# Expert tiles of 256 entries, the first 40 of them run under the finish and routing of the last batches

**Profile.** One profiled execution on the slowest core, in us unless ns is written; L12 is line 12 of the kernel. 1 busy time (PEld: TensorE's weight loads), 2 busy tenths in 40 slices (PEclk: granted clock), 3 DMA queues, 4 the chain that ended last, 5 costly groups with the idle time before them and its releaser, 6 DMA issues.

```text
span 2182.6 us, 32972 instructions
## 1 busy us (share of the span) xinstructions
PE 1979.8 (91%) x9452; PEld 1042.9 (48%) x9453; DVE 1138.0 (52%) x2348; ACT 922.9 (42%) x1744; POOL 796.8 (37%) x948
## 2 busy tenths in 40 slices
PE   5999999999999999999999532799999999999997
PEld 3344444444444444444444222466666666666664
DVE  5777777678677678777777224122222222222221
ACT  2666666566666566665656410111111112112111
POOL 2223232222444124542324433344444444444443
PEclk7999999999999999999999865899999999999999
DMA  3222222222222222222212003222222322322222
GB/s 91 72 75 83 91 77 81 70 82 78 63 91 83 68 75 75 93 68 89 71 63 73 30 1 97 35 44 45 47 43 44 48 44 43 46 46 43 45 47 34
DMA packets 160043, 135.93 MB, mean 62 GB/s; under 512 B 45928, under 2 KB 151520, under 8 KB 159936
## 3 DMA queue, kind: packets, MB, share of 16 engines
q1 hardware_dynamic: 129120, 98.66, 14.4%
q0 software_dynamic: 30016, 35.55, 10.3%
q10 hardware_dynamic: 800, 0.39, 0.1%
HBM read 48.39 MB, written 34.88 MB: 38 GB/s over the span
## 4 chain that ended last, share of the span: by engine, by line
PE 81%; ACT 6%; DVE 4%; issue 4%; POOL 3%; DMA 1%; SPq 0%; ACTq 0%; DVEq 0%; POOLq 0%
PE s L607 22%; PE s L400 17%; PE misc L400 14%; PE s L622 11%; PE pv L400 10%; PE s L615 3%; ACT prob L762 2%; POOL slots_scratch L1259 2%; PE s L600 1%; PE misc L452 1%; ACT o L660 1%; DVE mx L1046 1%; PE misc L456 1%; ACT qk L691 1%; PE misc L428 1%
## 5 line engine op out<-in xcount | busy, mean ns | idle before, releaser
L1046 DVE TENSOR_REDUCE mx<-s 128x1 f32<-128x512 f32 x1024 | 680.4, 685 | 292.7 <-PE s L400 280.2
L762 ACT ACTIVATE prob<-s 128x512 f32<-128x512 f32 x1024 | 595.9, 601 | 451.2 <-PE s L400 450.0
L400 PE MATMUL s<-stacks 101*128 101x512 bf16 (+1 forms) x2048 | 602.3, 385 | 42.5 <-ACT prob L762 15.8
L1333 POOL DMA_INDIRECT out<-prob,meta x135 | 213.8, 1584 | 413.3 <-DVE prob L1165 396.5
L826 ACT ACTIVATE xc<-s 128x512 f32<-128x512 f32 x135 | 80.6, 597 | 668.7 <-PE s L607 668.7
L400 PEld LDWEIGHTS s<-stacks 101*128 101x128 bf16 (+1 forms) x2048 | 190.0, 100 | 296.1 <-ACT prob L762 87.6
L1172 DVE TENSOR_TENSOR xc<-xc,s 128x512 f32<-128x512 f32 x135 | 92.8, 687 | 453.2 <-PE s L607 453.2
L400 PE MATMUL pv<-prob,vau 128*32 128x512 f32 x2048 | 274.1, 607 | 0.0
L607 PE MATMUL s<-wgs,attc 128*128 x540 | 258.0, 600 | 1.9 <-DVE attc L1158 1.6
L622 PE MATMUL s<-stacks,attc 128*128 x1080 | 255.6, 379 | 0.8 <-ACT attc L660 0.8
L607 PE MATMUL s<-wps,attc 128*128 x540 | 254.1, 593 | 0.0
(11 more groups left out here) (173 smaller groups left out, 1881.5 us busy)
## 6 DMA issues: line engine op xcount, KB each, us to landing
stacks<-parts SPq DMA_DIRECT2D x762, 64.0 KB, 2.6
xin<-in_L_attn_x SPq DMA_DIRECT2D x16, 512.0 KB, 4.2
xres<-in_L_attn_x SPq DMA_DIRECT2D x16, 512.0 KB, 4.0
xn_scratch<-xn SPq DMA_DIRECT2D x16, 512.0 KB, 3.0
out<-xres SPq DMA_DIRECT2D x16, 512.0 KB, 4.1
wgs<-in_L_ffn_wg SPq DMA_DIRECT2D x16, 256.0 KB, 2.7
wps<-in_L_ffn_wp SPq DMA_DIRECT2D x16, 256.0 KB, 2.9
stacks<-in_L_ffn_wo SPq DMA_DIRECT2D x1, 4096.0 KB, 15.4
```

What stands on the lines that cost most here:

```text
L400: return nc.tensor.matmul(o, l, r, start=start, stop=stop)
L762: nc.scalar.activation(prob[:, t % 2, u % GH, :], s2[:, u % 2, :], ACT.Exp).then_inc(exp_done, 1)
L1046: nc.vector.tensor_reduce(mx[:, g % 2, s % TT, s // TT:s // TT + 1], s1[:, s1_bank(g * STEP + s), :], AX_X, ALU.max)\
L1333: nc.gpsimd.indirect_dma_start(out, bass.IndirectOffsetOnAxis(ap=meta[:, r, 0:1], axis=0), ysb[:, r, :], None, compute_op=ALU.add).then_in ...
```

**Old kernel.**

| what | before |
|---|---|
| time, median of 3 runs | 2185.92 us (2183.31 to 2190.34) |
| the profiled execution: its own time, its span | 2184.31 us, 2182.6 us |
| TensorE matmul busy, weight loads | 1979.8 us (91%), 1042.9 us |
| VectorE, ScalarE, GpSimd busy | 1138.0, 922.9, 796.8 us |
| mean granted TensorE clock, DMA | 0.959 of full speed, 62 GB/s |
| chain that ended last | PE 81%, ACT 6%, DVE 4%, issue 4%, POOL 3%, DMA 1% |
| transfer of wo, 4096 KB | 15.4 us |
| expert adds (indirect DMA, line 1333) | 135, 1584 ns each on GpSimd |

**Computes.**

```python
x = x + attention(layernorm(x), Wq, bq, Wk, bk, Wv, bv, Wo)        # x: (16, 512, 256) float32, 16 heads of 16
# attention: softmax(q k^T / 4) v, with scores[0, last] and scores[last, 0] set to -1e9
n = layernorm(x)
scores = (n @ router_w.T + router_b) / max(temperature, 0.1)         # 8 experts
gates = sinkhorn(scores, 3)                                          # over each batch: rows and columns by turns
topv, topi = top_k(gates, 2); topv = topv / (sum(topv) + 1e-8)
g = relu(n @ wg[e]); p = n @ wp[e]                                   # wg, wp: (8, 256, 512)
out_e = (g * p) @ wo[e]                                              # wo: (8, 512, 256)
return x + (n + sum over the two chosen experts of topv * out_e)
```

**Patch.** Tiles have 256 entries (71 instead of 135). The tokens now stream as 256 columns through the array and the weights of wg and wp are what is loaded into it, so the hidden rows come out turned already and their four transposes fall away. wo has a buffer of its own, loaded in pieces during the batches; wg and wp are no longer kept in SBUF: each tile's expert (1 MB) is loaded into a ring of four by SyncE. Routing has four groups (of 4 batches each). After group 2 (batches 8 to 11) a table of the full tiles of batches 0 to 11 is made, and 40 tiles of it are placed at 12 units each from unit 1059 (35 units into body 16) on, between the jobs that finish batches 14 and 15 and the steps of the last group, whose start moves by 26 units. A second table covers the other 31 tiles. Entries are scattered one or two units at a time instead of all in one go.

```diff
-ROUTE_GROUPS = [(0, 4, 3), (4, 4, 3), (8, 4, 3), (12, 3, 1), (15, 1, 1)]
+ROUTE_GROUPS = [(0, 4, 3), (4, 4, 3), (8, 4, 2), (12, 4, 3)]
...
+EXPERTS, TOP, TILE = 8, 2, 256
+ENTRIES = TOP * BATCHES * 512
+TILES = (ENTRIES + EXPERTS * (TILE - 1)) // TILE
+EARLY = 40
...
+MOE_UNIT = UNITS_A_BATCH * BATCHES + 35
+PIECES = 12
+LATE = 26
...
+def moe_at(u):
+
+    i, k = divmod(u - MOE_UNIT, PIECES)
+    return (i, k) if 0 <= i < EARLY else None
...
-        wgs = sb("wgs", [P, NE * KT, FF], F32)
-        wps = sb("wps", [P, NE * KT, FF], F32)
+        wup = sb("wup", [P, RING, 2, KT, FF], F32)
+        wos = sb("wos", [P, NE * FT, E], F32)
... (TensorE)
+            def turn_in(i, r, rounds):
+                pe.wait_ge(tin_loaded[r % RING], 16 * HT * (uses(r, rounds) + 1))
+                wait(pe, tinT_read, i)
+                for k in range(KT):
+                    for h in range(HT):
+                        last = nc.tensor.transpose(psum_t[:, k, h * P:(h + 1) * P], tin[:, r % RING, h, k * P:(k + 1) * P],
+                                                   ident[:, :])
+                last.then_inc(tinT_full, 1)
+            def up(i, r, which, half, part):
+                o, full, read = ((psum_g, g_full, g_read), (psum_p, p_full, h_set))[which]
+                if part == 0:
+                    wait(pe, read, 2 * i + half - 1)
+                for k in range(KT):
+                    last = nc.tensor.matmul(o[half][:, part * TILE:(part + 1) * TILE],
+                                            wup[:, r % RING, which, k, (2 * half + part) * P:(2 * half + part + 1) * P],
+                                            tinT[:, r % 2, k, :], start=k == 0, stop=k == KT - 1)
+            def down(i, r, expert, part):
+                h = part // 2
+                if part == 0:
+                    pe.wait_ge(h_set, 2 * i + 2)
+                    wait(pe, y_read, i)
+                for f in range(part % 2 * 2, part % 2 * 2 + 2):
+                    last = nc.tensor.matmul(psum_y[:, h, :], hid[:, r % 2, f, h * P:(h + 1) * P],
+                                            wos[:, bass.ds(expert * FT + f, 1), :], start=f == 0, stop=f == FT - 1)
+            def early(u):
+                if u == MOE_UNIT - 3:
+                    pe.wait_ge(s1_read, B * UNITS)
+                    turn_in(0, 0, 0)
...
+                if k < 4 or k >= 8:
+                    up(i, r, k % 4 // 2, k // 8, k % 2)
+                else:
+                    if k == 4:
+                        turn_in(i + 1, r + 1, rounds)
+                    if i > 0:
+                        down(i - 1, r - 1, experts[i - 1], k - 4)
-            def turn_hidden(i):
-                for f in range(FT):
-                    last = nc.tensor.transpose(tile_hT[:, f * P:(f + 1) * P], hsb[:, f * P:(f + 1) * P], ident[:, :])
... (GpSimd)
+                if k == 8:
+                    if i > 0:
+                        add(i - 1, i - 1, 0)
...
+                    gather(i + AHEAD + 1, (i + AHEAD + 1) % METAS, (i + AHEAD + 1) // METAS,
+                           xn_d[0:EARLY_BATCHES * N, :] if i + AHEAD + 1 < EARLY else xn_d)
+                    scatter_some(2)
+                elif k == 11:
+                    if i > 0:
+                        add(i - 1, i - 1, 1)
+                    scatter_some(1)
+            def add(i, r, h):
+                r %= METAS
+                wait_apart(pool, y_read, i + 1)
+                wait_apart(pool, y_added, 16 * (HT * i + h))
+                nc.gpsimd.indirect_dma_start(out, bass.IndirectOffsetOnAxis(ap=meta[:, r, h, 0:1], axis=0),
+                                             ysb[:, r % RING, h, :], None, compute_op=ALU.add).then_inc(y_added, 16)
-                    if at % 4 == 2 or b >= B:
-                        for c, t in to_scatter[:1 if b < B else None]:
-                            scatter(c, t)
+                    if at % (4 if b < ROUTED_EARLY else 2) == 0 and UNITS * b + at < MOE_UNIT:
+                        scatter_some(1)
... (SyncE)
+            def load_up(i, r):
+                wait_apart(sp, p_full, 2 * (i - (RING - 1)))
+                expert = sp.value_load(tabu[0:1, 0, bass.ds(i, 1)], min_val=0, max_val=NE - 1)
+                for which, w in enumerate((wg, wp)):
+                    sp.dma_start(wup[:, r % RING, which, :, :],
+                                 w.rearrange("n (k p) f -> p (n k) f", p=P)[:, bass.ds(expert * KT, KT), :])\
+                        .then_inc(up_loaded[r % RING], 16)
```

More of the change, by code:

```diff
@@ L86, in route_places @@
     for n, (first, count, gap) in enumerate(ROUTE_GROUPS):
-        u = max(UNITS_A_BATCH * (first + count + 1) + 13, free)
-        for eng, name, it in ROUTE_STEPS:
+        u = max(UNITS_A_BATCH * (first + count + 1) + 13 + (LATE if n == LAST_GROUP else 0), free)
+        for eng, name, it in ROUTE_STEPS + (TABLE_STEPS if n >= EARLY_GROUP else []):
             while eng == "pe" and not bank_free(u):
@@ L156, in build @@
     J = BATCH_TILES
-    TOP = 2
     GT = 4 * TT
[L159 to L163, removed]
+    HT = TILE // P
+    REGION = B * N + TILE
+    BEYOND = TILES - ENTRIES // TILE + 1
+    MOST = B * N // TILE
+    IOTAS = 8
+    RING, METAS = 4, 8
+    ROUNDS = EARLY // METAS, TILES // METAS
     FT = FF // P
-    assert NT % RING == 0 and B == BATCHES and UNITS == UNITS_A_BATCH
+    assert EARLY % METAS == 0 and NE == EXPERTS and ENTRIES == TOP * B * N and TILES <= P
+    assert B == BATCHES and UNITS == UNITS_A_BATCH
     assert out.shape[0] == B * N + P
@@ L256, in build @@
         regoff = sb("regoff", [P, NE], F32)
[L257 to L266, removed]
+        steps_of = sb("steps_of", [P, MOST], F32)
+        tile_no = sb("tile_no", [P, 2], F32)
+        tile_at = sb("tile_at", [P, 2], F32)
+        start_of = sb("start_of", [P, NE], F32)
+        held = sb("held", [P, NE], F32)
+        reached_tile = sb("reached_tile", [P, NE, MOST], F32)
+        tiles_of = sb("tiles_of", [P, NE], F32)
+        tiles_to = sb("tiles_to", [P, NE], F32)
+        base_of = sb("base_of", [P, NE + 1], F32)
+        base_gap = sb("base_gap", [P, NE], F32)
+        over = sb("over", [P, NE], F32)
+        tile_col = sb("tile_col", [P, 2], F32)
+        tabu = sb("tabu", [1, 2, P], U32)
         padu = sb("padu", [1, NE], U32)
@@ L344, in build @@
         entry_placed = sem("entry_placed")
-        up_loaded = sem("up_loaded")
+        up_loaded = [sem(f"up_loaded{r}") for r in range(RING)]
         down_loaded = sem("down_loaded")
-        meta_loaded = [sem(f"meta_loaded{r}") for r in range(RING)]
+        meta_loaded = [sem(f"meta_loaded{r}") for r in range(METAS)]
         tin_loaded = [sem(f"tin_loaded{r}") for r in range(RING)]
@@ L504, in route @@
                     last = mm(o[:, nt * NE:2 * nt * NE], ones[:, :], chosen[:, 0:nt, :])
+                elif name == "table_rows":
+                    pe.wait_ge(tile_col_set, n - EARLY_GROUP + 1)
+                    for row in range(2):
+                        last = mm(o[0:1, row * P:(row + 1) * P], tile_col[:, row:row + 1], ident[:, :])
                 last.then_inc(job_full[bank], 1)
@@ new lines, in up @@
+            def up(i, r, which, half, part):
[6 more added lines that the diff above has]
+                                            tinT[:, r % 2, k, :], start=k == 0, stop=k == KT - 1)
+                if part == 1:
+                    last.then_inc(full, 1)
@@ new lines, in down @@
+            def down(i, r, expert, part):
[6 more added lines that the diff above has]
+                                            wos[:, bass.ds(expert * FT + f, 1), :], start=f == 0, stop=f == FT - 1)
+                if part == 3:
+                    last.then_inc(y_full, 1)
@@ L588, in _ @@
             pe.wait_ge(route_const, 3)
-            for b in range(B + 2):
+            for b in range(BODIES):
                 body(b)
[L593 to L601, removed]
@@ L618, in down @@
[L618 to L640, removed]
@@ L642, in _ @@
[L642 to L653, removed]
@@ L654, in _, with tile @@
-            tile(NT, 0, NT // RING, last=True)
+            def tile(i, r, rounds, nothing_in=False):
+                expert = expert_of(i - 1)
+                pe.wait_ge(tinT_read, i + 1)
+                pe.wait_ge(up_loaded[r % RING], 16 * 2 * (uses(r, rounds) + 1))
+                for half in range(2):
+                    for which in range(2):
+                        for f in range(2):
+                            up(i, r, which, half, f)
+                    if half == 0:
+                        if not nothing_in:
+                            turn_in(i + 1, r + 1, rounds)
+                        for part in range(4):
+                            down(i - 1, r - 1, expert, part)
@@ L657, in _ @@
+            pe.wait_ge(table_set, 2)
+            with pe.Fori(*ROUNDS) as j:
+                for r in range(METAS):
+                    tile(j * METAS + r, r, j)
```

(189 more changed lines are left out.)

230 lines of the change are left out of this document (130 added, 100 removed).

**Estimate beforehand.** TensorE was taken to bound the expert part, and the wait for routing its start: 1240 + 768 + 25 + 10 + 15 = 2058 us, plus 2 us from span to time, gave 2060 us, range 2030 to 2105 us.

**Outcome.** The edit saved 5.0% of the run time.

The changed kernel takes 2078.11 us, the median of 4 runs (2073.15 to 2081.83), against 2188.11 us for the kernel before (now the median of 4 runs); the ratio is 0.9499 with an interval of 0.9468 to 0.9529. The profiled execution took 2075.12 us, its span is 2073.1 us. The time lies inside the range of the prediction, 18 us over the 2060 us that it named.

The account below looks back on a forecast made before the run.

Parts of the forecast that it names:

- The start of the tiles: After attention: without the block of scatters the last scores are weighed some 20 us earlier, tiles following at about 1240 us.
- the predicted 2058: Whole kernel: the forecast span in us, to which 2 us from span to time were added for 2060 us.
- The tile: Expert part: 24 matmuls of 256 columns and four transposes take 10.8 us per 256 entries; 71 tiles make 768 us.
- What comes on top of the tiles: Tile part: 25 us for the last batches' jobs sharing TensorE, some 10 us for hand-overs where routing holds VectorE or GpSimd.
- The way to the other side: Adds per tile, stretched to 6.6 us each by weight traffic, set 13.2 us per tile, ending at 2192 us; slower: chance 0.04.
- The end: After the last tile: the last adds to the output take 15 us.

**Why the prediction was right, and where a term was off.**

**The main cause: TensorE no longer stands idle between the last attention work and the first expert tile.** Before, the last values were weighed at 1260 us and the first expert transposes started at 1375 us, with TensorE idle for some 86 us of the time between (39.9 us of it in one wait for normed rows, 23.4 in one for the first gathered rows); earlier it had already waited 21.5 us for the layer norm of batch 14. These gaps closed for two reasons that the change brought together. With the changed kernel's tiles held back until the routing was over, and all else left as it was, the kernel took 2138.6 us against 2078.1: 60.5 us are work put under the routing, some 10 of them through gathers that in that run waited longer behind scatters. With one condition of the kernel before changed, so that GpSimd scatters the waiting entries one at a time and not 18 and 24 in one go, the old kernel took 2142.5 us against 2189.7: 47.2 us come from a chain that no longer stands behind a queue. The two sum to 107.7 of the 111.6 us between 2189.7 and 2078.1. The 3.9 us that are left hold all the rest, among it the cheaper tiles and an attention part that became slower; of these only the slower attention part was tried, from the other side (below).

**The start of the tiles (said: 1240 us; the last scores 20 us earlier without the block of scatters).** Right in kind, 15 us off in size: the first tile began at 1255.4 us. In the old kernel with its scatters spread, where attention ran as before, the last values were weighed up to 1241 us, so the 20 us were right. The span of the profiled execution, 2073.1 us, is 15 us over the predicted 2058, and this term alone makes that up. It is the one that was mis-sized: I took attention to run as before, and it had become 18 us slower. The last score came at 1227.0 us and not at 1208.9. The way from the last score to the tiles was 3 us shorter, so that the tiles began 15 and not 18 us late.

Two pieces that the change put into the attention part held TensorE. In batch 0 a 16 KB transfer of 8-byte filler entries, issued just ahead of the copies that fill the score stacks, made TensorE wait 5.25 us where it had waited 0.92; two stores of 128 KB queued between them landed after 7.9 and 7.3 us, and after 1.7 and 1.8 us in the run without the fillers there. Near 1123 us a chain of 15 to 18 dependent VectorE operations, put into one step, held it for 3.1 us and the maxima behind it. After both waits TensorE ran at the lower of its two levels, 1.2 GHz (granted clock 0.50 from 94 to 98 and from 1127 to 1133 us), and a pair of score matmuls took 1.06 us instead of 0.60. Behind the fillers the 71st score came 7.1 us later than before (103.68 against 96.62 us): 4.3 us of longer wait and 2.8 us at the lower clock. The table step is worth some 3 to 6 us, an estimate from the lag behind the run with fillers and table moved: it grows from 12.0 us at the 897th score, or 8.7 at the 931st, to 14.6 at the 971st. The rest of the 18 us builds up elsewhere between 100 and 1100 us and was not traced to a cause. With the table cut into ten steps and the fillers sent after the last batch, the last score came at 1212.4 us, the first expert transposes at 1239.0 and the whole took 2067.1 us. "TensorE: Matmul & The Clock Gate" of the Trainium skill (Part 1: The HAM clock gate) says that the clock gate has been seen at two levels only, half and full rate; the trace agrees: the granted clock is 1.00 from 1110 to 1120 us and 0.50 from 1127 to 1133 us, and the 0.85 from 1120 to 1130 us is a mean over both. "DMA: Bandwidth & Descriptors" of the Trainium skill (Specifications) puts the least transfer at line rate at 512 bytes; the trace agrees in kind: the 16 KB of 8-byte entries took 7.2 us to land, 256 KB of wo 2.7 us at the median.

**The tile (said: 24 matmuls of 256 columns and four transposes, 10.8 us).** Exact: 10.80 us between tiles in the second half. The estimate was taken from starts, not from the modelled ends. Beside the old 5.82 us for 128 entries (between the starts of the wg matmuls at 1388.70 and 1394.52 us) this is 7% cheaper for each entry, but 71 tiles have 142 times 128 entries and the old kernel ran 135, so the saving is 786 - 767 = 19 us on paper. It does not show in the tile part: from the first expert transposes to the end it took 2182.6 - 1375.0 = 807.6 us before and 2073.1 - 1253.6 = 819.5 us after. The second of these holds the jobs of the last batches, which stood ahead of the tiles before, and the waits of the next term.

**What comes on top of the tiles (said: 25 us of jobs of the last batches and 10 us of hand-overs).** Measured from the first tile's matmuls to the end of the last tile: 802.7 - 71 x 10.80 = 35.9 us. TensorE's jobs of the last batches took some 13 us between starts (16 with their modelled ends), and TensorE waited 16.4 us, 15.5 of them for gathered rows; the remaining 7 us are tile work that ran slower around both, some 2 of them at the lower clock. So the sum was right by luck: the jobs were taken twice too large and the waits and hand-overs twice too small. The hand-over that mattered is not a routing step that holds VectorE; GpSimd issues two adds, two gathers and three scatters a tile while the last group's entries go out, and such a round took 11.8 to 13.1 us (once 18.6) against 10.80 for TensorE. Of each round 1.9 to 3.2 us were waits for an add to land (once 9.0); without them the round would be shorter than the tile. With the rows asked for one tile earlier TensorE's waits for them fell from 15.5 to 9.6 us and the kernel took 2071.4 us.

**The way to the other side (said: the adds, two in a row per tile, stretched to 6.6 us by the stream of weights).** As a limit on the whole it did not come: with 120 to 160 GB/s moving, where 45 did, an add lands in 4.1 us at the median and not 3.8 (once 9.3). It did show in small while the last scatters stood in the same queue: there the waits for landings, 30.3 us in some 12 rounds, lengthened GpSimd's rounds beyond the tile. From 1700 us on TensorE waits for nothing that has to do with them, and 10.80 us hold two of them. The weights that are loaded anew for each tile cost TensorE no wait at all.

**The end (said: 15 us).** 2073.1 - 2058.15 = 15.0 us: two adds in a row after the last tile, the second issued at 2064.23 us. By the median of 4.1 us it has landed near 2068 us; what fills the last 5 us no row names.

**What to carry to other kernels.**

A stage that waits for a decision (routing, a table, a sort) can be fed from the part of the data that was decided earlier; what that brings is the idle time of the limiting engine between the stages, so read that gap from the timeline before the form of the work. Look first at what the deciding chain stands behind in an engine's queue: here one condition that spread a block of scatters gave 47 us, over two fifths of the gain. And look at what is moved into the stage that was full before: a filler transfer and a chain of small dependent operations, each harmless by its length, were worth some 11 us there, partly through the slower clock that followed.

**What the runs showed that I had not expected.**

The first wait for the moved fillers is 4.3 us longer than before, yet with the lower clock after it the kernel was seven scores behind at 100 us (67 of the score maxima had started, against 74 before). Fillers of the same kind stand beside the longest wait for gathered rows, 5.45 us, as well. The smaller cost of the tile, 10.80 against 11.64 us for 256 entries, was hardly to be seen in the end: held back behind the routing, the new tiles gave 2138.6 us (with the slower attention part), and the old ones behind a routing without its block of scatters 2142.5 us. And the stream of 1 MB per tile, which raised the traffic of this stage from 45 to some 145 GB/s, left TensorE's pace untouched from 1700 us on.
